# Second attention: projected keys, two heads' scores on the rows of one array, fp32 value products

### Which function is being tuned?

```python
kv = context @ Wkv                       # context: 1601 rows of 128; 16 heads of 64
k, v = jnp.split(kv, 2, axis=-1)
q = x @ Wq                               # x: 256 rows of 128
dots = jnp.einsum('bhnd,bhmd->bhnm', q, k) * SCALE
dots = dots - (1.0 - mask.astype(jnp.float32))[:, None, :, None] * MASK_NEG
attn = jax.nn.softmax(dots, axis=-1)
out = jnp.einsum('bhnm,bhmd->bhnd', attn, v)
return out.transpose(0, 2, 1, 3).reshape(b, n, h * d) @ Wout + bout
```

### Which lines change?

The first attention no longer builds A; GpSimd scales and splits Wq and Wk into fp16 parts instead. Keys are projected per pair of heads into a 128 x 1601 tile (64 rows for each head): those of the first pair in the mixture of experts, the others in the second attention, copied by VectorE and split by GpSimd, in a ring of four. A step is now a pair of heads and 128 queries, 32 steps. The two heads' score products each contract over 64 rows, on the upper and the lower half of the array, issued in turn; one half of the context for both heads fills all four score banks. Values and turned weights are kept in fp32: a turned bank is copied once, by ScalarE for the first head and by VectorE for the second, and the value product is one fp32 product for each head and tile, turned weights one step and value products two steps behind the scores. The diff, cut to its core:

```diff
-    for n in range(4):
-        place(("wT", n), 1, NT + 2 * n)
-        place(("A", n), 1, NT + 9 + 3 * n)
...
+            def split_w1(pair, src, k):
                 w = slice(k * BANK, (k + 1) * BANK)
-                return halves([x[:, w] for x in sh.wv1], wkv1_in[:, INNER + w.start:INNER + w.stop])
...
+                return halves([x[:, w] for x in pair], src[:, w])
...
+            def scaled(src):
+                def write():
+                    nc.gpsimd.tensor_scalar(src, src, W_SCALE, 1.0, ALU.mult, ALU.mult).then_inc(s_prep, 1)
+                    pool.wait_ge(s_prep, done.up())
+                return write
...
+            for pair, src, scale in ((sh.wk1, wkv1_in[:, 0:INNER], True), (sh.wv1, wkv1_in[:, INNER:], False),
+                                     (sh.wq1, wq1_in[:, :], True)):
+                if scale:
+                    preparations.append(scaled(src))
+                for k in range(INNER // BANK):
+                    preparations += split_w1(pair, src, k)
...
+                    if kind == "k":
+                        s0, r = CH[n]
+                        mm = nc.tensor.matmul(out[:, 0:r], sh.wk1[x][:, 0:P], sh.ctx16[0][y][:, s0:s0 + r],
+                                              start=(i == 0), stop=(i == 2))
...
+            def k_low(n):
+                s0, r = CH[n]
+                dve.wait_ge(s_khi, n + 1)
+                stt(out=sh.k[0][1][:, s0:s0 + r], in0=vbank[n % VBANKS][:, 0:r], scalar=1.0 / W_SCALE,
+                    in1=sh.k[0][0][:, s0:s0 + r], op0=ALU.mult, op1=ALU.subtract).then_inc(s_klo, 1)
...
+        first, second = ([("t", s - 1, i, c) for c in range(NC)] if 1 <= s <= UNITS else [] for i in range(2))
+        pv = [("pv", s - 2, t) for t in range(NT)] if s >= 2 else []
+        half = [[("scores", s, k)] if s < UNITS else [] for k in range(2)]
+        v, k, other = ([j for j in extra[s] if j[0] in kind] for kind in ("v", "k", "qy"))
...
+            return pv + [("project", HP - 1, HP)]
...
+        end = [("project", 0, HP - 1)] if s == UNITS else []
+        return [*half[0], *first[:2], *v[:1], *first[2:], *v[1:], *pv[:4], *half[1], *pv[4:9], *second[:2], *pv[9:11],
+                *second[2:], *k[:1], *pv[11:], *k[1:], *other, *end]
...
+    def emptier(j):
+        if j[0] == "v" or (j[0] == "t" and j[2] == 0):
+            return "act"
+        return "dve"
...
+        qT = [sb(f"qT{i}", [P, QPAIRS, SQ], F16) for i in range(2)]
+        kT, v = sh.k, sh.v
+        k_in = [sb(f"k_in{i}", [P, BANK]) for i in range(2)]
...
+        eT = [[sb(f"eT{k}_{i}", [P, NT, P]) for i in range(2)] for k in range(2)]
...
+        def taken(i, half):
+            return score[:, 2 * BANK * i:2 * BANK * i + (SK - 2 * BANK if half else 2 * BANK)]
...
                     _, b, p = j
-                    for i in range(2):
-                        for n, (x, y) in enumerate(PASSES):
-                            mm = nc.tensor.matmul(bk_[:, i * SQ:(i + 1) * SQ], sh.A[x][:, 2 * p + i, :],
-                                                  x16[y][:, b * SQ:(b + 1) * SQ], start=(n == 0), stop=(n == 2))
+                    for n, (x, y) in enumerate(PASSES):
+                        mm = nc.tensor.matmul(bk_[:, 0:SQ], sh.wq1[x][:, p * P:(p + 1) * P],
+                                              x16[y][:, b * SQ:(b + 1) * SQ], start=(n == 0), stop=(n == 2))
+                elif j[0] == "k":
+                    _, b, p, c = j
+                    s0, r = CH[c]
+                    for n, (x, y) in enumerate(PASSES):
+                        mm = nc.tensor.matmul(bk_[:, 0:r], sh.wk1[x][:, p * P:(p + 1) * P],
+                                              sh.ctx16[b][y][:, s0:s0 + r], start=(n == 0), stop=(n == 2))
                 elif j[0] == "v":
                     _, b, half, t = j
...
+                if q == 0 and n:
+                    pe.wait_ge(s_k, k_jobs.index(("k", b, p, 2 * half + 1)) + 1)
+                if d or half:
+                    pe.wait_ge(s_sub, 4 * d + 2 * half)
                 for s0, r in CH[2 * half:2 * half + 2]:
-                    for n, (x, y) in enumerate(PASSES):
-                        mm = nc.tensor.matmul(score[:, s0:s0 + r], qA[x][:, 2 * (p % QPAIRS) + i, q * P:(q + 1) * P],
-                                              sh.ctx16[b][y][:, s0:s0 + r], start=(n == 0), stop=(n == 2))
+                    for m, (x, y) in enumerate(PASSES):
+                        for i in range(2):
+                            rows = slice(DH * i, DH * (i + 1))
+                            at = s0 - 2 * BANK * half
+                            mm = nc.tensor.matmul(taken(i, half)[:, at:at + r], qT[x][rows, n % QPAIRS, q * P:(q + 1) * P],
+                                                  kT[n % K_RING][y][rows, s0:s0 + r], start=(m == 0), stop=(m == 2))
                 mm.then_inc(s_score, 1)
...
-                    w = [slice((2 * p + i) * DH, (2 * p + i + 1) * DH) for i in range(2)]
-                    for i in range(2):
-                        mm = nc.tensor.matmul(rows[i], v[0][0:r, t, w[i]], x[i].rearrange("k s q -> k (s q)"),
-                                              start=(t == 0), stop=(t == NT - 1), skip_group_check=True)
-                    for i in range(2):
-                        mm = nc.tensor.matmul(rows[i][:, 0:SQ], v[1][0:r, t, w[i]], x[i][:, 0, :],
-                                              start=False, stop=(t == NT - 1), skip_group_check=True)
...
+            def pv(d, t):
+                b, p, q = unit(d)
+                if t == 0:
+                    if d:
+                        pe.wait_ge(s_out, d)
+                    wait_emptied(pe, ("t", d, 0, NC - 1))
+                    wait_emptied(pe, ("t", d, 1, NC - 1))
+                    wait_emptied(pe, ("v", b, p // (HP // 2), NT - 1))
+                r = KT[t][1]
+                for i in range(2):
+                    h = 2 * p + i
+                    mm = nc.tensor.matmul(out_acc[DH * i:DH * (i + 1), 0:P], v[0:r, t, h * DH:(h + 1) * DH],
+                                          eT[d % 2][i][0:r, t, :], start=(t == 0), stop=(t == NT - 1),
+                                          skip_group_check=True)
...
+        def turned(j):
+            _, d, i, c = j
             lo, hi = 4 * c, min(4 * c + 4, NT)
             r = KT[hi - 1][1]
-            return ([eT[u // PU % 2][i][0:r, lo:hi, s, q * P:(q + 1) * P] for s in range(2)]
-                    + [bk_[0:r, 0:(hi - lo) * P].rearrange("p (t q) -> p t q", q=P)])
+            return (eT[d % 2][i][0:r, lo:hi, :],
...
+            def copy_turned(j):
+                act.wait_ge(s_filled, jobs.filled(j))
+                if j[1] >= 2:
+                    act.wait_ge(s_pv, j[1] - 1)
+                dst, src = turned(j)
+                nc.scalar.activation(dst, src, ACT.Copy).then_inc(s_emptied["act"], 1)
...
+            def split_k(j):
+                _, b, p, c = j
+                m, n = k_jobs.index(j), b * HP + p
+                s0, r = CH[c]
...
+                    pool.wait_ge(s_score, 2 * QT * (n - K_RING + 1))
+                src = k_in[m % 2][:, 0:r]
+                hi, lo = (x[:, s0:s0 + r] for x in kT[n % K_RING])
+                nc.gpsimd.tensor_scalar(hi, src, 1.0, 1.0, ALU.mult, ALU.mult).then_inc(s_khi, 1)
+                pool.wait_ge(s_khi, m + 1)
+                nc.gpsimd.tensor_tensor(lo, src, hi, ALU.subtract).then_inc(s_k, 1)
             def split_gu(m):
...
+                elif j[0] == "k":
+                    m, r = k_jobs.index(j), CH[j[3]][1]
+                    if m >= 2:
+                        dve.wait_ge(s_k, m - 1)
+                    nc.vector.tensor_scalar(k_in[m % 2][:, 0:r], bk_[:, 0:r], 1.0 / W_SCALE, None,
...
+                    if j[1] >= 2:
+                        dve.wait_ge(s_pv, j[1] - 1)
+                    dst, src = turned(j)
+                    nc.vector.tensor_copy(dst, src).then_inc(s_emptied["dve"], 1)
...
+            def take(d, i, half):
+                b, _, q = unit(d)
+                u = 2 * d + i
+                if i == 0:
+                    dve.wait_ge(s_score, 2 * d + half + 1)
+                if half == 0 and d >= 2:
+                    dve.wait_ge(s_filled, jobs.filled(("t", d - 2, i, NC - 1)))
+                w = slice(0, 2 * BANK) if half == 0 else slice(2 * BANK, SK)
+                nc.vector.tensor_scalar(e[u % SLOTS][:, w], taken(i, half), sh.mask_fill[:, b * QT + q:b * QT + q + 1], None,
                                         ALU.add, ALU.min, accum_out=least2[u % SLOTS][:, half:half + 1]).then_inc(s_sub, 1)
...
+            def least_of(d, i):
+                dve.wait_ge(s_sub, 4 * d + 3 + i)
+                u = 2 * d + i
                 x = least2[u % SLOTS]
-                nc.vector.tensor_tensor(least[u % SLOTS][:, :], x[:, 0:1], x[:, 1:2], ALU.min).then_inc(s_least, 1)
...
             for j in lead_in:
-                if j in split:
+                if emptier(j) == "dve":
```

(199 more changed lines are left out.)

237 lines of the change are left out of this document (89 added, 148 removed).

### Where does the old version spend its time?

The page is one execution under the profiler, slowest core; times in us unless marked ns, Lnnn a source line. Parts: engine busy times, 40 slices in busy tenths (PEclk is TensorE's granted clock), DMA queues, the critical chain, the costliest instruction groups (busy, mean ns, idle before and its releaser), DMA issues. The chain is left out here.

```text
span 683.4 us, 13724 instructions; the slowest of 8 cores (678.4 to 683.4 us)
## 1 busy us (share of the span) xinstructions
PE 634.9 (93%) x4706; PEld 340.6 (50%) x4706; DVE 560.9 (82%) x1230; ACT 492.5 (72%) x1363; POOL 276.0 (40%) x397
## 2 busy tenths in 40 slices
PE   5779999999999897989999999999999999999777
PEld 3433323443422354555565655556655555556535
DVE  3479999888888575989898999899789899997556
ACT  2389999899999764877767777777577776666324
POOL 2102224234432003866642255553355554564204
PEclk9799999999999999999999999999999999999879
DMA  6226740000000001000000000100000000010000
GB/s 106 82 62 154 219 97 1 2 3 1 2 1 0 2 1 36 1 0 1 1 1 2 1 1 1 29 4 1 2 1 1 1 1 1 1 36 5 1 1 17
DMA packets 25723, 15.10 MB, mean 22 GB/s; under 512 B 14387, under 2 KB 23477, under 8 KB 25526
## 3 DMA queue, kind: packets, MB, share of 16 engines
q1 hardware_dynamic: 25654, 14.22, 8.6%
HBM read 10.67 MB, written 0.26 MB: 16 GB/s over the span
## 5 line engine op out<-in xcount | busy, mean ns | idle before, releaser
L802 ACT ACTIVATE a_e<-a_score,a_neg_max 128x256 f32<-128x256 f32 (+1 forms) x416 | 189.6, 546 | 18.5 <-DVE a_neg_max L910 18.4
L1558 ACT ACTIVATE a_eT<-a_bank 128x512 f16<-128x512 f32 (+1 forms) x256 | 128.5, 514 | 77.5 <-PE a_bank L1445 77.5
L1681 DVE TENSOR_TENSOR a_eT<-a_bank,a_eT 128x512 f16<-128x512 f32 (+1 forms) x256 | 145.8, 584 | 30.5 <-ACT a_eT L1558 29.0
L1660 POOL TENSOR_SCALAR a_e<-a_e,a_recip 128x1601 f32<-128x1601 f32 x64 | 102.7, 1605 | 162.9 <-DVE a_recip L1713 162.9
L910 DVE TENSOR_REDUCE a_neg_max<-a_score 128x2 f32<-128x512 f32 (+1 forms) x208 | 134.3, 679 | 32.7 <-PE a_score L699 31.8
L1460 PE MATMUL a_score<-ctx,a_qA 128*128 128x512 f16 (+1 forms) x768 | 151.5, 333 | 0.8 <-DVE a_qA L1678 0.8
L1445 PE MATMUL a_bank<-ident,a_e 128*128 128x128 f32 (+1 forms) x832 | 133.4, 278 | 3.4 <-DVE a_eT L1681 3.3
L1703 DVE TENSOR_SCALAR_CACHE_REDUCE a_e<-a_score,mask_fill 128x1024 f32<-128x1024 f32 (+1 forms) x128 | 133.4, 1042 | 2.5 <-PE a_score L1460 2.3
L1445 PEld LDWEIGHTS a_bank<-ident,a_e 128*128 128x128 f32 (+1 forms) x832 | 98.0, 140 | 38.9 <-issue 10.1
L802 ACT ACTIVATION_READ_ACCUMULATOR a_e<-a_score,a_neg_max 128x1 f32 (+1 forms) x416 | 116.5, 280 | 0.0
L1573 ACT ACTIVATE a_e<-a_e,a_least 128x1601 f32<-128x1601 f32 x64 | 104.4, 1631 | 11.6 <-DVE a_least L1709 10.8
(11 more groups left out here) (221 smaller groups left out, 678.2 us busy)
## 6 DMA issues: line engine op xcount, KB each, us to landing
a_k_op<-a_k_parts SPq DMA_DIRECT2D x28, 100.1 KB, 2.2
a_mask_i<-in_mask_BxSxS_ik SPq DMA_DIRECT2D x2, 1089.0 KB, 9.1
a_mask_i<-in_mask_BxSxS_ik SPq DMA_DIRECT2D x2, 512.0 KB, 7.1
a_ctx_rows<-in_ctx SPq DMA_DIRECT2D x2, 512.0 KB
a_wkv_in<-in_L_xattn_Wkv SPq DMA_DIRECT2D x1, 1024.0 KB
a_ctx_rows<-in_ctx SPq DMA_DIRECT2D x2, 256.0 KB, 3.7
a_wq_in<-in_L_xattn_Wq SPq DMA_DIRECT2D x1, 512.0 KB
a_w_e_in<-in_L_ffn_ew SPq DMA_DIRECT2D x1, 512.0 KB
```

The source lines that it names most:

```text
L802: ex = nc.scalar.activation(e[n % SLOTS][0:r, i, :], score[w % SCORES][0:r, i % 2, :], ACT.Exp, bias=neg_max[n % SLOTS][0:r, i:i + 1], acc ...
L1558: nc.scalar.activation(hi, src, ACT.Copy, scale=1.0 / A_SCALE if j[0] == "q" else 1.0).then_inc(s_hi, 1)
L1660: nc.gpsimd.tensor_scalar(x, x, recip[u % SLOTS][:, 0:1], SCALE, ALU.mult, ALU.mult).then_inc(s_norm, 1)
L1681: ins = nc.vector.tensor_tensor(lo, src, hi, ALU.subtract)
```

### How fast was the old version?

| what | us |
|---|---|
| median of 3 timed runs (lowest to highest) | 686.12 (685.49 to 686.24) |
| span of the profiled execution, its slowest core | 683.4 |
| spans of all 8 cores in that execution | 678.4 to 683.4 |
| busy in that span: TensorE, VectorE, ScalarE, GpSimd | 634.9, 560.9, 492.5, 276.0 |

### What was expected?

TensorE was taken to bound the second attention: its terms there, with a lost wait of 0.9 us, gave an 11.0 us step instead of 11.5, 16 us over 32 steps, plus perhaps 2 from the first attention: 668 us, 80% range 648 to 694.

### Faster or slower?

Slower: a run takes 0.89% more time than it did.

The changed kernel takes 691.96 us (median of 4 runs, 690.63 to 692.15) against 686.18 us before, a ratio of 1.0089 with a 95% interval of 1.0074 to 1.0103: slower by 5.8 us, where 668 was forecast. That is inside the stated range of 648 to 694, but the forecast was a gain. In some executions the cores of one die show a lower clock and take longer; all times and ratios here leave those out. The profiled execution spans 685.3 to 688.8 us on its eight cores.

The account below looks back on a forecast made before the run.

Parts of the forecast that it names:

- Scores side by side on the rows save 2.0 us a step: TensorE, second attention: two heads' score products on row halves take half of about 4.1 us, 2.0 saved per new step.
- keys cost 1.05: TensorE, second attention: projecting keys costs one unit's score work per two steps, 1.05 us added per step.
- value products 1.1: TensorE, second attention: value products in fp32 go from 2.5 to 3.6 us per step, 1.1 added.
- queries give back 0.15: TensorE, second attention: fewer query products give back 0.15 us per step.
- the strongest way to the other side: Second attention: row-half products run one after the other, step 13.0 us, kernel about 732; no chance of its own, slower 0.23.
- That TensorE sets the step: Second attention: TensorE is the bound, busy in all 70 us of one stretch, VectorE close behind at 62.88.
- TensorE loses its present wait for double copies: Second attention: TensorE's wait for double copies in the old kernel goes away, about 0.9 us per step.
- the forecast gain of 16 us: Second attention: the new step read as 11.0 us instead of 11.5, 32 times 0.5 is 16 us saved.
- VectorE's idle time at the score banks: Second attention: VectorE idles about 0.9 us per step while the second half is computed, about 0.8 at the step's start.
- the chain of takes and scores alone: Second attention, softer rival: take, score, take alone sets a 12 us step, some 700 us; no chance of its own.
- Dropping A, the product of Wq and Wk, in the first attention: First attention: no longer building A gives perhaps 2 us.
- the mixture of experts stays even: Mixture of experts: its time stays even, no gain or loss.

Follow-up runs that it names:

- warm products: Changed kernel plus sixteen products into an unused bank, filling TensorE's 3.83 us wait ahead of the first turned weights: 690.53 us, ratio 1.0066 to the kernel before.

### Why was the prediction wrong?

The main cause: the second attention is paced by TensorE before and after, and TensorE's work there did not shrink: 372.9 us before and 372.0 after, without idle time. Scores gave back 59.3 us, queries 4.0 and turning 2.5; projecting keys took 34.6, fp32 value products 27.5 more and value projections 1.6 more. A step of two heads and 128 queries took 11.31 us before and 11.33 after, on all eight cores alike. The 5.8 us by which the kernel is slower come from the pipeline's start, where the first two steps take 6.2 us longer; the other parts about cancel (3.7 us more up to the first exponential, 3.2 less from the 63rd on). Of the 6.2 us, two changes to the first step explain 2.8; the cause of the other 3.4 stays open.

- *Scores side by side on the rows save 2.0 us a step, keys cost 1.05, value products 1.1, queries give back 0.15; the sum is about zero.* Right. Divided by 32 steps the stage shows 1.85 saved, 1.08, 0.86 and 0.13: nothing to speak of is left. The Trainium skill, "TensorEngine Tiling (Array Packing)", section "Theoretical Speedup", gives up to twice the rate where a dimension is at most 64; the trace agrees, with 12 products of 512 columns over 64 rows in 1.39 us where 6 over 128 rows took 1.30, or 1.87 times the rate. So the strongest way to the other side, two products on row halves running one after the other and some 732 us, did not come about.
- *That TensorE sets the step.* Right. With the scores issued head by head instead of in turn TensorE's time for them rose by 28.2 us, and the kernel by 28.7. With the keys of the last 12 pairs left out, work that has no part in the exchange of score banks with VectorE, a step fell from 11.33 to 10.72 us.
- *TensorE loses its present wait for double copies, about 0.9 us a step.* This is the step that failed, and with it the forecast gain of 16 us. There was no such wait: TensorE was idle for 6.5 us in the whole stage before, and for 2.8 from 300 to 600 us of it, about 0.1 a step. Before the change, the groups of turns from 290 to 590 us had waited 2.3 us in all for VectorE's copies:

```profile
L1445 PE MATMUL a_bank<-ident,a_e 128*128 128x128 f32 x632 | 94.8, 276 | 1.0 <-DVE a_eT L1681 0.8
...
L1445 PE MATMUL a_bank<-ident,a_e 128*65 128x128 f32 x53 | 16.0, 302 | 1.5 <-DVE a_eT L1681 1.5
```

The prediction doesn't say where its 0.9 comes from. What fits is the difference of two misread numbers. One is the old step, taken as 11.5 us from 52 score takes that start in a 300 us window; the starts of all 64 exponentials give 11.31. The other is the sum of TensorE's work, if priced from the closest starts seen, 0.109 us for a turn, while the 832 turns took 107.8 us, 0.130 each, beside 3.4 us of idle time before them. They still take 0.127 each with a single copy, and most of the excess depends on what follows: another turn or a score product starts 0.109 us after a turn, a value product 0.20 to 0.23, and still 0.20 or more with a single copy. So this is mostly their own price and not a wait.
- *VectorE's idle time at the score banks belongs to the new step, and the chain of takes and scores alone might set a step of 12 us, some 700 us for the kernel.* It was not the limit: from 330 to 600 us the profile lists no wait of TensorE for another engine, and from 300 to 600 us TensorE was idle for 2.1 us. But a limit is close. Without the keys of the last 12 pairs TensorE's key products took 28.0 us less and 29 steps only 17.7 (the kernel, by one execution, 14.0), the turns now waiting for the normalised weights; with fp16 values and weights alone it had 70.7 us less for value products and the kernel took 28.3 less, at 10.41 us a step. There the turns and the key projections waited 19.9 us, from 330 to 600 us, for VectorE's copies of turned banks. The Trainium skill, "TensorEngine Tiling (Array Packing)", section "PSUM Bottleneck", warns that the copies out of PSUM may become the limit after a fourfold speedup of TensorE by tiling; these waits agree with the direction, at a much smaller gain.
- *The pipeline's start* was not in the sum. The first weights now come from a step with two heads, four banks exchanged whole and four key chunks to split. TensorE waited 3.83 us for them, and about the end of that wait its clock fell to half speed for a while on seven of the eight cores (on core 5 the mean granted clock was 0.72 from 278 to 286 us). Moving one query projection out of the first step and two key splits behind the first normalisations brought the first two steps from 23.57 to 20.74 us (17.33 before the change); filling the wait with products whose result is not used, to 21.92. The kernel's time fell by 1.9 and 1.6 us with that, but the intervals overlap, so only the traces show this gain.
- *Dropping A, the product of Wq and Wk, in the first attention gives perhaps 2 us; the mixture of experts stays even.* Half right: on core 5 3.0 us came back, and the mixture of experts, which now projects the first keys, took 3.5 more (25.7 to 29.2).

That the kernel's end is shorter, from the 63rd exponential on, fits a pair's two heads being exponentiated one right after the other, but was not tested. The attention's own part of that end took 22.2 us before on every core, and after the change 20.3 on five cores and 18.8 on three.

### What carries over to other kernels?

When an engine is busy all through a stage, add up its work from the start of one instruction to the start of the next over the whole stage, before claiming a wait that a change could remove; a best-case interval times a count leaves a remainder that looks like a wait and isn't. Halving one product's price helps only if the operands that make this possible, here projected keys and fp32 copies, do not cost the same engine as much. A coarser step fills later: look at the first steps of a stage apart from the rest, and at what an in-order engine has ahead of the first link of the chain.

### What did the runs show of the hardware that was not expected?

- Issued head by head, twelve products over 64 rows started as one, one, two, two, two, two, one, one, in eight rounds of 0.215 us, not in the eleven that strict order of issue allows: products for the idle row half began before products issued earlier for the other half had started. The records do not name the half, but in order of issue only one round of two is possible. So within TensorE the list was not worked strictly in program order, as the description of the kernel before has it for every engine.
- In seven of the eight cores the granted clock was at one half, 1.2 instead of 2.4 GHz, for a stretch that began about the end of the 3.83 us wait (on core 5 the mean was 0.72 from 278 to 286 us). The one core that stayed at full clock needed 21.92 us for its first two steps, the same as every core with warm products.
- A value product of fp32 shows as two records of 110.1 / 1664 = 0.066 us each to the next start, two heads side by side; in fp16 it is one record of 39.4 / 832 = 0.047 us.
